# A four-layer transformer kernel: another order for the series and the first attention, float32r scores, and work moved between engines

**Profiler page.** One profiled execution on the slowest core, in us unless ns is written; L12 is line 12 of the kernel. 1 busy time (PEld: TensorE's weight loads), 2 busy tenths in 40 slices (PEclk: granted clock), 3 DMA queues, 4 the chain that ended last, 5 costly groups with the idle time before them and its releaser, 6 DMA issues.

```text
span 131.6 us, 2868 instructions; the slowest of 8 cores (127.8 to 131.6 us)
## 1 busy us (share of the span) xinstructions
PE 120.1 (91%) x1096; PEld 106.0 (81%) x1096; DVE 75.6 (57%) x258; ACT 57.8 (44%) x174; POOL 40.0 (30%) x56
## 2 busy tenths in 40 slices
PE   7976999889999999999999999968969989899992
PEld 7965888788999879888789974658858979699991
DVE  1246804855546868849649982737674967251241
ACT  3050470139533789986037311460600146187450
POOL 3162699278300300010220004998930101100000
PEclk9999559999999999967999999999999999999999
DMA  4799999999995890000000000000000000000001
GB/s 58 192 281 299 295 292 352 334 323 341 346 314 182 250 380 15 0 0 5 0 5 0 2 0 0 5 0 2 5 0 0 0 0 0 5 0 0 2 0 27
DMA packets 3473, 14.20 MB, mean 108 GB/s; under 512 B 385, under 2 KB 1154, under 8 KB 2818
## 3 DMA queue, kind: packets, MB, share of 16 engines
q1 hardware_dynamic: 3458, 14.00, 33.3%
HBM read 13.93 MB, written 0.07 MB: 106 GB/s over the span
## 4 chain that ended last, share of the span: by engine, by line
PE 64%; DVE 20%; ACT 8%; issue 5%; POOL 1%; POOLq 0%; DVEq 0%
PE bank L1465 14%; PE bank L1482 11%; PE bank L1385 8%; PE bank L1399 4%; ACT hs L533 4%; PE bank L1261 4%; PE bank L1236 3%; PE bank L1228 3%; PE bank L1248 2%; DVE Km L841 2%; DVE rinv L820 1%; PE bank L1201 1%; DVE hs L888 1%; PE bank L1367 1%; PE bank L1196 1%
## 5 line engine op out<-in xcount | busy, mean ns | idle before, releaser
L1385 PE MATMUL bank<-ones 128*128 128x128 f32 x170 | 24.7, 296 | 1.0 <-POOL ones L378 1.0
L1385 PEld LDWEIGHTS bank<-ones 128*128 128x128 f32 x170 | 23.1, 212 | 1.1 <-POOL ones L378 1.0
L1465 PE MATMUL bank<-xnT,moe 128*128 128x128 f32 x160 | 21.7, 278 | 0.3 <-DVE xnT L729 0.3
L1465 PEld LDWEIGHTS bank<-xnT,moe 128*128 128x128 f32 x160 | 19.5, 192 | 0.7 <-DVE xnT L729 0.7
L626 ACT ACTIVATE hs<-bank,moe 128x128 f32<-128x128 f32 x48 | 14.0, 369 | 9.3 <-PE bank L1465 9.3
L1482 PE MATMUL bank<-moe,hs 128*128 128x128 f32 x120 | 16.6, 277 | 0.3 <-DVE hs L1020 0.3
L1482 PEld LDWEIGHTS bank<-moe,hs 128*128 128x128 f32 x120 | 14.8, 192 | 0.7 <-DVE acc L976 0.4
L372 POOL TENSOR_TENSOR rstd<-veps,neghalf 128x1 f32<-128x1 f32 x7 | 3.9, 557 | 37.7 <-DVE veps L715 37.7
L976 DVE SCALAR_TENSOR_TENSOR acc<-bank,wgt,acc 128x128 f32<-128x128 f32 x16 | 5.6, 349 | 10.0 <-PE bank L1482 9.9
L1399 PE MATMUL bank<-early 128*128 128x128 f32 x54 | 7.4, 280 | 1.1 <-DVE early L756 1.1
L1399 PEld LDWEIGHTS bank<-early 128*128 128x128 f32 x54 | 6.6, 191 | 1.5 <-DVE early L756 1.3
(11 more groups left out here) (305 smaller groups left out, 234.4 us busy)
## 6 DMA issues: line engine op xcount, KB each, us to landing
moe<-moe_in SPq DMA_DIRECT2D x4, 1028.0 KB, 17.7
moe<-moe_in SPq DMA_DIRECT2D x4, 768.0 KB, 18.6
moe<-moe_in SPq DMA_DIRECT2D x4, 514.0 KB, 13.2
params<-params_in SPq DMA_DIRECT2D x1, 1100.0 KB, 25.2
params<-params_in SPq DMA_DIRECT2D x1, 802.0 KB, 9.0
params<-params_in SPq DMA_DIRECT2D x1, 768.0 KB, 24.0
params<-params_in SPq DMA_DIRECT2D x1, 455.0 KB, 6.8
early<-gens_in SPq DMA_DIRECT2D x1, 384.0 KB, 4.8
```

The lines of the kernel that those rows point to most:

```text
L1385: mm(bank[ps][:, 0:128], ones[:], ones[:], start=True, stop=True)
L1465: last = mm(up_at(m, e)[:, cols], expert(m, e)[:, cols], xnT[:, n], start=True, stop=True)
```

**Timings so far.**

| | before |
|---|---|
| median of 3 runs | 132.94 us (131.88 to 133.29) |
| the profiled execution: time, and span of its slowest core | 133.39 us, 131.6 us |
| spans of the 8 cores | 127.8 to 131.6 us |
| granted clock of the 8 cores, mean | 0.961 (the slowest core) to 1.000 |
| TensorE busy | 120.1 us, 91% |
| VectorE busy | 75.6 us, 57% |
| ScalarE busy | 57.8 us, 44% |
| GpSimd busy | 40.0 us, 30% |
| chain that ended last, by engine | PE 64%, DVE 20%, ACT 8%, issue 5%, POOL 1% |

**Computes.**

```python
# layer 0: attention over 16 heads of 8, then a mixture of experts,
# whose output is turned by three matrix exponentials
scores = jnp.einsum('bnqhd,bnkhd->bnhqk', qp, kp) * scale
attn = jax.nn.softmax(scores, axis=-1)
...
for i in range(NROT):
    moe_out = moe_out @ expm(gens[i])
...
# layer 2: causal attention over 16 heads, then a feed-forward part
# with ternary weights and 8-bit activations
scale = 1.0 / jnp.clip(jnp.mean(jnp.abs(w)), 1e-05)
wq = jnp.clip(jnp.round(w * scale), -1.0, 1.0) / scale
...
# layer 3: linear attention over the context
k = jax.nn.softmax(k, axis=2)
ctx = jnp.einsum('bhnd,bhne->bhde', k, v)
out = jnp.einsum('bhnd,bhde->bhne', q, ctx)
```

**Patch.**

- First attention: 12 fills instead of 17 at the start, and 4 more after the queries; keys and values are projected ahead of the transpose of the normed input; VectorE makes the masked keys straight from PSUM instead of from ScalarE's copy; the first product of the series stands behind the scores.
- Series: one orientation is summed instead of both; the other is made by transposes and a copy. GpSimd's sums are half as wide. VectorE's part of the eighth order stands behind the attention output, the first squaring among the experts, and each later step of the squarings one expert later.
- Third attention: the scores for the maxima take float32r copies of the queries and masked keys; the turned scores stay float32.
- Linear context: ScalarE copies it out of PSUM and GpSimd scales it; before, VectorE did both.
- Weight quantisation: ScalarE scales and rounds, VectorE clips and subtracts; before, GpSimd did all of it.

```diff
+        WARM, EARLY_FILL = 12, 4
...
             def head_keys(K):
-                pool.wait_ge(k_ready, K + 1)
+                pool.wait_ge(k_ready, K)
                 pool.wait_ge(st_ps, GR * K)
                 in_group(Km[:], kT[:, K]).then_inc(km_ready, 1)
+                if K == 2:
+                    pool.wait_ge(km_ready, 3)
+                    in_group(Kmr[:], kT[:, K]).then_inc(km_ready, 1)
...
-            def weight_quant(k):
-
-                w = par(("l2_wg", "l2_wu", "l2_wd")[k])
-                link(nc.gpsimd.tensor_scalar(wr[:, 0], w, wsc[:, 1, k:k + 1], MAGIC, ALU.mult, ALU.add))
-                link(nc.gpsimd.tensor_scalar(wr[:, 1], wr[:, 0], MAGIC, 1.0, ALU.subtract, ALU.min))
-                nc.gpsimd.tensor_scalar(wq[:, k, :], wr[:, 1], -1.0, None, ALU.max).then_inc(wq_ready, 1)
-                pool.wait_ge(wq_ready, k + 1)
+            def linear_context():
+
+                pool.wait_ge(ctx_copied, 2)
+                pool.wait_ge(null_made, 1)
+                pool.wait_ge(bd_made, 1)
+                link(nc.gpsimd.tensor_tensor(Bs, Bs, nullpart, ALU.add))
+                for s in range(2):
+                    rr = slice(64 * s, 64 * s + 64)
+                    nc.gpsimd.tensor_tensor(Bd[rr, :, rr], Bs[rr], km[rr, 4].unsqueeze(2).broadcast_to([64, BLOCKS, LD]),
+                                            ALU.mult).then_inc(bd_ready, 1)
+                pool.wait_ge(bd_ready, 2)
...
-            link(nc.gpsimd.tensor_scalar(flat(scaled), flat(gen), X5 / X4 * SCALED, 0.0, ALU.mult, ALU.add))
-            link(nc.gpsimd.tensor_tensor(flat(high), flat(scaled), idt6, ALU.add))
+            idt3 = ident.unsqueeze(1).broadcast_to([128, 3, 128])
+            link(nc.gpsimd.tensor_scalar(scaled[:, 0], gen[:, 0], X5 / X4 * SCALED, 0.0, ALU.mult, ALU.add))
+            link(nc.gpsimd.tensor_tensor(high[:, 0], scaled[:, 0], idt3, ALU.add))
+            nc.gpsimd.tensor_scalar(scaled[:, 1], gen[:, 0], SCALED, 0.0, ALU.mult, ALU.add)
             value_columns(0)
-            pool.wait_ge(gen2_ready, 2)
-            link(nc.gpsimd.tensor_scalar(flat(scaled), flat(gen2), X6 / X4 * SCALED ** 2, 0.0, ALU.mult, ALU.add))
-            link(nc.gpsimd.tensor_tensor(flat(high), flat(scaled), flat(high), ALU.add))
-            nc.gpsimd.tensor_scalar(flat(scaled), flat(gen), SCALED, 0.0, ALU.mult, ALU.add).then_inc(high_summed, 1)
+            pool.wait_ge(gen2_ready, 1)
+            link(nc.gpsimd.tensor_scalar(scaled[:, 0], gen2[:, 0], X6 / X4 * SCALED ** 2, 0.0, ALU.mult, ALU.add))
+            nc.gpsimd.tensor_tensor(high[:, 0], scaled[:, 0], high[:, 0], ALU.add).then_inc(high_summed, 1)
             pool.wait_ge(high_summed, 1)
-            link(nc.gpsimd.tensor_tensor(flat(pw), flat(scaled), idt6, ALU.add))
-            link(nc.gpsimd.tensor_scalar(flat(scaled), flat(gen2), Y2 * SCALED ** 2, 0.0, ALU.mult, ALU.add))
-            nc.gpsimd.tensor_tensor(flat(pw), flat(scaled), flat(pw), ALU.add).then_inc(low_summed, 1)
-
-
+            link(nc.gpsimd.tensor_tensor(pw[:, 0], scaled[:, 1], idt3, ALU.add))
+            link(nc.gpsimd.tensor_scalar(scaled[:, 0], gen2[:, 0], Y2 * SCALED ** 2, 0.0, ALU.mult, ALU.add))
+            nc.gpsimd.tensor_tensor(pw[:, 0], scaled[:, 0], pw[:, 0], ALU.add).then_inc(low_summed, 1)
...
             head_keys(2)
+            linear_context()
             deviation(4)
-            pool.wait_ge(q_ready, 3)
-            pool.wait_ge(wsc_ready, 1)
-            weight_quant(0)
-            weight_quant(1)
-            deviation(5)
-            weight_quant(2)
-
             pool.wait_ge(params_loaded[5], 16)
             nc.gpsimd.tensor_tensor(gwo, par("l3_wo").rearrange("p (j d) -> p j d", j=BLOCKS),
                                     par("lno_g").unsqueeze(2).broadcast_to([128, BLOCKS, D]), ALU.mult).then_inc(gwo_made, 1)
+            deviation(5)
...
             def keys_values(K, ps):
                 act.wait_ge(kv_ps, K + 1)
-                if K == 0:
-                    act.wait_ge(params_loaded[0], 16)
                 if K == 1:
                     act.wait_ge(params_loaded[2], 16)
                 if K == 2:
                     copy(kT[:, K], bank[ps][:, 0:128]).then_inc(k_ready, 1)
-                elif K == 1:
+                else:
                     nc.scalar.activation(kT[:, K], bank[ps][:, 0:128], ACT.Identity, bias=par(f"l{K}_bk"),
                                          accum_out=ksum[:]).then_inc(k_ready, 1)
-                else:
-                    nc.scalar.activation(kT[:, K], bank[ps][:, 0:128], ACT.Identity, bias=par(f"l{K}_bk")).then_inc(k_ready, 1)
-                if K:
-                    values_copied(K, ps)
+                values_copied(K, ps)
             def values_copied(K, ps):
                 copy(V[:, K], bank[ps][:, 128:256]).then_inc(v_ready, 1)
...
+                    act.wait_ge(ctx_ps, 1)
+                    for s in range(2):
+                        rr = slice(64 * s, 64 * s + 64)
+                        copy(Bs[rr], bank[6][rr].rearrange("p (j e) -> p j e", j=BLOCKS)[:, :, rr]).then_inc(ctx_copied, 1)
                 else:
                     if K == 0:
+                        act.wait_ge(params_loaded[0], 16)
                         nc.scalar.activation(qT[:, 0], src, ACT.Identity, bias=par("l0_bq")).then_inc(q_ready, 1)
+                        act.wait_ge(km_ready, 1)
                         values_copied(0, 3)
...
+                        squared_half(0, 0)
+                        squared_half(0, 1).then_inc(sq_ready, 1)
+                        act.wait_ge(abel_ps, 1)
+                        nc.scalar.activation(abel[:, 0], bank[5][:, 0:128], ACT.Gelu).then_inc(abel_ready, 1)
+                    if m == 0 and e == 1:
                         squared_half(1, 0).then_inc(turn_ready, 1)
-                    if m == 0 and e == 1:
+                    if m == 0 and e == 2:
                         squared_half(1, 1).then_inc(sq_ready, 1)
                     if m and e == 0:
                         router()
                     if m == 1 and 2 <= e < 5:
                         act.wait_ge(params_loaded[4], 16)
-                        nc.scalar.activation([qs, qe, o3][e - 2], par(("l2_wg", "l2_wu", "l2_wd")[e - 2]), ACT.Abs,
+                        nc.scalar.activation(weights_scaled[e - 2], par(("l2_wg", "l2_wu", "l2_wd")[e - 2]), ACT.Abs,
                                              accum_out=wabs[:, e - 2:e - 1]).then_inc(wabs_ready, 1)
+                if m == 1:
+
+                    act.wait_ge(wsc_ready, 1)
+                    act.wait_ge(ones_made, 3)
+                    for k in range(3):
+                        nc.scalar.activation(weights_scaled[k], par(("l2_wg", "l2_wu", "l2_wd")[k]), ACT.Identity, bias=magic[:],
+                                             scale=wsc[:, 1, k:k + 1]).then_inc(wscaled, 1)
...
-            squared_half(0, 0)
-            squared_half(0, 1).then_inc(sq_ready, 1)
+            act.wait_ge(pw_turned, 1)
+            copy(pw[:, 1], bank[7][:, 0:384].rearrange("p (g n) -> p g n", g=3)).then_inc(pw_ready, 1)
...
-            def halves(ps):
-                return [(a, bank[ps + a][:, 0:384].rearrange("p (g n) -> p g n", g=3)) for a in range(2)]
-
             def series_eighth():
+
                 dve.wait_ge(gen_ps, 3)
                 dve.wait_ge(high_summed, 1)
-                for a, fourth in halves(6):
-                    nc.vector.scalar_tensor_tensor(mid[:, a], gen2[:, a], X3 * SCALED ** 2 / FOURTH, fourth, ALU.mult, ALU.add)
-                    last = nc.vector.scalar_tensor_tensor(high[:, a], fourth, X7 / X4 * FOURTH, high[:, a], ALU.mult, ALU.add)
-                last.then_inc(mid_ready, 1)
-
-            def series_sum(a):
-                dve.wait_ge(gen_ps, 4 + a)
+                nc.vector.scalar_tensor_tensor(mid[:, 1], gen2[:, 1], X3 * SCALED ** 2 / FOURTH,
+                                               bank[7][:, 0:384].rearrange("p (g n) -> p g n", g=3), ALU.mult, ALU.add)
+                nc.vector.scalar_tensor_tensor(high[:, 0], bank[6][:, 0:384].rearrange("p (g n) -> p g n", g=3), X7 / X4 * FOURTH,
+                                               high[:, 0], ALU.mult, ALU.add).then_inc(mid_ready, 1)
+
+            def series_sum():
+                dve.wait_ge(gen_ps, 4)
                 dve.wait_ge(low_summed, 1)
-                nc.vector.scalar_tensor_tensor(pw[:, a], bank[6 + a][:, 0:384].rearrange("p (g n) -> p g n", g=3), X4 * FOURTH,
-                                               pw[:, a], ALU.mult, ALU.add).then_inc(pw_ready, 1)
+                nc.vector.scalar_tensor_tensor(pw[:, 0], bank[6][:, 0:384].rearrange("p (g n) -> p g n", g=3), X4 * FOURTH,
+                                               pw[:, 0], ALU.mult, ALU.add).then_inc(pw_summed, 1)
...
+                        nc.vector.tensor_tensor(qTr[:], bank[4][:, q_at], rstd_row[:], ALU.mult).then_inc(q_ready, 1)
```

(127 more changed lines are left out.)

1 line of the change is left out of this document (removed).

**After the run.** Run time went down by 3.6%.

| | before | after |
|---|---|---|
| time, median of 4 runs | 132.47 us (131.88 to 133.29) | 127.69 us (127.53 to 127.94) |
| ratio | | 0.9637, 95% interval 0.9572 to 0.9701 |
| profiled execution: time, span of the slowest core | 133.39, 131.6 us | 127.94, 125.9 us |
| spans of the 8 cores | 127.8 to 131.6 us | 124.8 to 125.9 us |
| GpSimd busy | 40.0 us | 25.7 us |

The ratios in this document leave out executions in which one die ran over 1% longer than the other at a lower clock; two such, of the kernel with only the masked keys changed, took 141.8 and 142.8 us.

What follows compares the result with a forecast made beforehand. TensorE was taken to pace the first layer, waiting only for VectorE or its own fill. Layer 0 minus 1.8, clock minus 0.8, float32r minus 0.5, linear context 0.3, quiet GpSimd minus 0.5: minus 3.9, so 129.0 us, between 126.8 and 131.4.

Steps and rivals of the forecast that it cites:

- First scores 2.3 us earlier: First attention: real products after 12 fills and keys straight from PSUM bring the first scores about 2.3 us earlier.
- The masked keys' 2.30 us: First attention: after the fill, the masked keys stand alone in the chain for 2.30 us on VectorE.
- Product order: one series product into the attention, plus 0.7, and a pair out from ahead of the output product, minus 1.4: First layer, TensorE: first series product enters busy time, plus 0.7; the 1.39 us pair goes behind as one half, minus 1.4.
- First squaring among the experts, plus 1.2: First layer: the first squaring now lies wholly among the experts, plus 1.2 us.
- That leaves minus 1.8 us: First layer: sum of earlier scores, moved products and the first squaring, minus 1.8 us.
- The clock, minus 0.8: Slices at 13 to 20 us at 0.5 clock: less standing still ahead should spare part, minus 0.8 us.
- float32r, minus 0.5: Later scores: float32r should halve their 1.10 us, minus 0.5.
- quiet GpSimd beside the feed-forward part, minus 0.5: Two passes of 256 columns took 1.13 us while GpSimd worked, 0.48 a moment later; with it quiet, minus 0.5.
- linear context, minus 0.3: Moving the linear context off VectorE frees the reciprocal a little: an allowance of 0.3 us.
- The other side, half clock in the first attention behind a shorter fill: First attention at half clock on some core, about 5 us more, 134 us; slower by over 1% given 0.05.

**Why the prediction was right in the total and wrong in layer 0.**

The main cause of the measured gain is GpSimd's series sum in layer 0, which held VectorE and, through it, TensorE. In the kernel before, six operations of 768 columns ran one behind the other for 9.0 us; VectorE waited 1.6 us for their end ahead of the norm, on seven of eight cores, and TensorE stood still for 2.4 us. The change halves their width and takes VectorE's sum from in front of the norm; the pause is 0.7 us. With the sum put back to full width in the kernel after, and its wait for both halves of the second power with it, the kernel took 132.89 us instead of 127.69. With it halved alone in the kernel before (which leaves out one orientation of the series), it took 129.63 instead of 132.75; with VectorE's sum alone moved behind the statistics, 130.18.

GpSimd's wide operations had a second effect: on three of eight cores VectorE's masked keys waited beside one of them, took 2.06 to 2.29 us and put the first scores at 10.9 to 11.0 us. The change makes the keys from PSUM, in 0.75 us. That alone left the time at 132.85 against 132.39 us, since the clock still fell behind the pause; but with the pause at 1.5 us the three slowest cores were the three with late keys. So both had to go, and how the gain divides between them isn't separated.

What the pause cost has two parts, the pause itself and the clock behind it. In the profiled executions of all kernels, the granted clock fell within 0.7 us of the pause's end on 8 of 23 cores that stood still for 2.4 us and on 6 of 8 that stood still for 2.6 us, each time to 0.50, the lower level of 1.2 GHz, for 10.2 us on the worst; it fell there on none of 32 cores whose pause was 0.7, 1.1 or 1.5 us. One core in eight is enough, since the slowest counts. That the longer pause brings the fall is shown in both directions: the full width put back in the kernel after made the pause 2.6 us and brought six falls, and moving VectorE's sum alone in the kernel before made it 1.5 us and left none, with TensorE's list the same in each pair.

Point by point:

- *First scores 2.3 us earlier.* This step failed. On an undisturbed core they came 0.1 us earlier, in the mean of the cores 0.9 us (9.99 to 9.09). The fill held them little: the first parameters land at 6.82 us, and five fills more cost about 0.6 us. The masked keys' 2.30 us was true of three of eight cores; on the others they took 0.69 to 0.88 us. Taken from PSUM alone, they took 0.75 us everywhere and the kernel's time did not move. And the sum left out the four fills that the change adds behind the queries: on an undisturbed core they stood right ahead of the scores for 0.89 us, where the first series product had stood for 0.94.
- *Product order: one series product into the attention, plus 0.7, and a pair out from ahead of the output product, minus 1.4.* Right: scores to output product 0.64 us shorter.
- *First squaring among the experts, plus 1.2.* Too small: the stretch of the experts grew by 1.87 us, since the products of another branch (the bias and the product with `abel_w`, 0.83 us) moved there too. About 1.1 us of the 2.45 us gained ahead of the experts is this same work moved (from the normed input to the first expert product 1.54 us instead of 2.68); the other 1.3 us is the wait for GpSimd.
- *"That leaves minus 1.8 us" for layer 0.* This step failed by leaving out the wait for GpSimd altogether. The rows came from the slowest core, where TensorE at half clock reached the output product late enough for GpSimd to be done, so that they didn't show the wait. On undisturbed cores layer 0 gained 1.3 us, and between the two slowest cores, from 42.29 to 37.85 us at the rotated output, 4.4.
- *The clock, minus 0.8.* The direction was right, the size too small and the cause only half named: I put it to standing still before the first scores. That fits the slowest core of the kernel before, whose clock fell behind its wait for the keys; but the two other cores with such a wait had no fall, and on cores 0 and 7 it came behind the pause ahead of the experts, which the prediction did not name. The distance from the least to the most disturbed core fell by 2.7 us; the shares of the clock and of the late keys in that aren't separated.
- *float32r, minus 0.5; quiet GpSimd beside the feed-forward part, minus 0.5; linear context, minus 0.3.* Right in mechanism: 0.63, 0.82 and 0.13 us measured (the last is the second attention from its scores to its output product, 16.68 to 16.55). The second was undersized: one more rounding, which took 0.52 us beside GpSimd, took 0.23. The third was oversized. With these later parts alone the kernel took 130.58 instead of 132.75 us, of which its stages account for 1.5 us.
- *The other side, half clock in the first attention behind a shorter fill.* It did not happen: no core of the kernel after had a granted clock below 1.00 between 6 and 44 us.

So the total, 129.0 us, lay within 1.3 us of the measured 127.69, partly by luck: too much was put to the start, nothing to the wait that mattered, and the two errors offset each other.

**What to carry to other kernels.**

With eight cores, read the chain on an undisturbed core as well as on the slowest. The slowest also shows what happened to that core alone; the waits that all the others share show what the program does, and a slow stage can hide the next wait. Price a pause of TensorE by what its clock does behind it too: here 2.4 us of pause cost some cores 1.4 to 2.8 us more in the stretches behind it, and 1.5 us cost none anything. And when work stands first in an engine's list, ask what it waits for, not how long it is: the sum that blocked the norm was 0.56 us long.

**What the runs showed of the hardware.**

- A VectorE operation with two inputs in SBUF waited for a GpSimd one of the same kind that had started first, and GpSimd's waited for VectorE's where that had started first. On one core of the kernel before GpSimd's ran from 8.51 us for 1.80: VectorE's keys, from 8.64, took 2.22 and ended 0.55 us behind it. On another core VectorE's started first, at 8.90 for 0.86, and GpSimd's took 2.12. With one input in PSUM VectorE took 0.75 us where GpSimd's had started first, at 8.10 us against 8.46, and GpSimd's took its 0.99 us. The Trainium skill states this in *SBUF — State Buffer*, section "Who interferes with whom": the shared port pair is held by whoever starts first, for a whole instruction, and a VectorE instruction with two SBUF inputs contends with a GpSimd one that reads SBUF. The trace agrees with that rule in both orders.
- float32r products of 32x128 by 512 took 0.44 us for the four row groups where float32 took 1.10 us, in half as many instructions (4 instead of 8 in the trace).
- What is left open: of the 5.2 us that the full width cost in the kernel after, the part of the later start (that kernel also waits for both halves of the second power) wasn't separated from the part of the width. Why the clock falls on one core and not on its neighbour behind the same pause stays open, and so does what brings the half-speed stretch between 52 and 57 us on six of eight cores of the kernel after.
